# Tokenizer stage and mix stage of an audio tower in one program, with the first mix slice woven into the last batches

## The chip, the core and the metric

The kernel runs on one core of one Trainium2 chip. The metric is device time in microseconds for one execution. "PE" is TensorE, "DVE" VectorE, "ACT" ScalarE, "POOL" GpSimd and "SP" SyncE, which only issues DMAs here.

## What is computed

Input x has 32 sequences of 256 rows with 256 features, all float32. Three blocks follow one another. The first pools an attention down to 64 tokens per sequence, so 2048 tokens in all:

```python
h = tok(x)                                  # 32 x 64 x 256
h = h + attn(layernorm(h))
h = h + ffn(layernorm(h))

def tok(x):
    q, k, v = x @ Wq, x @ Wk, x @ Wv
    w = softmax(q @ k.T / 16)               # 256 x 256 per sequence
    pooled = mean of each 4 rows of w       # 64 x 256
    a = pooled @ v
    return (a - mean(a)) * rsqrt(var(a) + 1e-5) * gamma + beta
```

`attn` is a recurrent block. From the normed tokens and the tokens before them it forms four mixed inputs (each x + xx*(lo + time_maa), lo from a low-rank product with a tanh), from these r, k, v, a gate and three low-rank sigmoids, a key kk normed per head of 16, and decays; then a recurrence runs over the 64 tokens of each sequence, and its output is normed, gated and projected. `ffn` is a mixture of eight experts with two chosen per token.

## The kernel before

The program is a row of stages, each a block in which every engine has its own in-order list of instructions, written by hand, with semaphores between them: `tok_stage`, `mix_stage`, `scan_stage`, `out_stage`, `ffn_stage`. A stage begins when all engines have ended the one before it. The change touches the first two.

**tok_stage** goes over 32 batches (sequences). For batch n, TensorE does g = Wqk x (`g_mm`, L238), the scores (`s_mm`, L247), the pooling of the exponentials (`pool_mm`, L257) and px (`px_mm`, L268); for each pair of batches (16 pairs, 128 tokens) it does attn (`attn_mm`, L276), and later two transposes (`tr_mm`, L284) of the normed tokens. VectorE does the row maximum (L356), the pool weights, and for each pair `moments` (L370 to L373), `norms` (an inverse square root in 14 small dependent links, L66 to L60, and two scalings, L379 and L382), `affine` (L388 to L391) and `copy_xnT` (L395), which puts the transposed normed tokens into `xnT`, the input of the mix stage. A pair's work is spread over the steps of later batches: attn of pair p is normed one step on, z of the pair two batches after that. So after the last batch (n=31) four steps are left in which only this tail runs (`steps`, `range(B - 1, LAST)`).

**mix_stage** goes over 8 slices of 256 tokens (4 sequences, two tiles t of 128 tokens). For a slice s, in the names of the code:

- `shift(s)` on VectorE (L769, L771) takes differences of neighbouring tokens. It needs `xnT` of the slice.
- `low1(s)` on TensorE (L591, L594), `lows(s)` on ScalarE (L677, tanh), `low2(s, groups)` on TensorE (L607): the low-rank product, in four groups g.
- `mixes(s, groups)` on VectorE (L781, L784): the four mixed inputs xm. Three groups are mixed ahead, the fourth one turn later.
- `hidden(s)` on TensorE (L614 to L620) and `hiddens(s)` on ScalarE (L681 to L687).
- `tile(s, t)` on TensorE (L630 to L650): r and gate, k and v, then the sigmoid inputs and kkk (together the tile's second half).
- `tiles(s)` on VectorE (L790) adds kkk and k into kk. `squares(s)` on ScalarE (L721), `norms(s)` on VectorE (L794 to L67), `roots(s)` on GpSimd (L555 to L558, twelve small links) and the root product kk*rn (L814) norm it. b (L816) and the decay (L821) follow.
- `rates`, `keys`, `bonuses` on VectorE (L801 to L803, L809 to L812, L825 to L827), `cumulate` on TensorE (L585), `logs`, `copy_sums`, `exps` and `decays` on ScalarE.
- `products(s)` on GpSimd (L567 to L572) writes what the scan loads; SP stores it.

The engines' orders in a turn s are, for VectorE, the lines below, and for TensorE tile(s,0), low2(s+1, groups 0 to 2), tile(s,1), low2(s+1, group 3), hidden(s+1), cumulate(s), low1(s+2). So low2(s+2) comes after tile(s+1,0).

```python
            for s in range(SLICES):
                tiles(s, s % 2)
                if s < LAST:
                    mixes(s + 1, (3,))
                if s + 2 < SLICES:
                    shift(s + 2)
                if s >= 1:
                    bonuses(s - 1, (s - 1) % 2)
                norms(s)
                rates(s, s % 2)
                keys(s, s % 2)          # ends with the root product and b
                decayed(s)
                if s + 2 < SLICES:
                    mixes(s + 2, range(3))
```

The weights of the mix stage are loaded by SP at the end of the tok stage, behind the loads of the last batches (L205).

## Time and profile before

| | |
|---|---|
| median of 3 runs | 1298.11 us (1297.26 to 1299.21) |
| the profiled execution | 1300.18 us |
| its span | 1298.4 us |
| tok stage | 0 to 233.6 us |
| mix stage | 233.9 to about 422 us |
| scan stage | from 425.7 us |
| TensorE busy | 1039.6 us (80%) |
| VectorE busy | 902.6 us (70%) |
| ScalarE busy | 396.6 us (31%) |
| GpSimd busy | 609.0 us (47%) |

The busy times are sums over stages of different kinds, so they say little of one stage. The timeline gives the instructions of an engine in order of time, with the idle time ahead of one and what ended it in brackets. A few of the same kind in a row stand in one row, with their count and the time from the first start to the last end. A float32 matmul counts as two passes, so that a row with x4 is two matmuls of the code. The windows view gives busy time of each engine in a stretch, and the granted TensorE clock (1.00 is full).

### The profile page before, as it was taken

Reading aid. Unit: us, or ns where it says so; the run is one execution under the profiler, and the core shown is the slowest. Engines: PE = TensorE matmul, PEld = TensorE weight load, DVE = VectorE, ACT = ScalarE, POOL = GpSimd, SP = SyncE. Lnnn points to the kernel's source line nnn. Section 1 sums busy time; section 2 is a strip of 40 time slices with the busy share of each in tenths; the row PEclk is TensorE's granted clock in tenths of the full one; section 3 lists DMA queues with packets and bytes.
Section 4 is the critical chain, followed back from the end, with each engine's and each line's share of the span. In section 5 each row is a group of like instructions: output and inputs, shape, how many; then the busy total and the mean of one; then the engine's idle time right before and its main releaser. Section 6 shows DMA issues by size and latency. Waiting matters only on the chain. (4 is left out here: it accounts for less than half of the span.)

```text
span 1298.4 us, 17153 instructions
## 1 busy us (share of the span) xinstructions
PE 1039.6 (80%) x4608; PEld 754.1 (58%) x4608; DVE 902.6 (70%) x1918; ACT 396.6 (31%) x817; POOL 609.0 (47%) x709
## 2 busy tenths in 40 slices
PE   7999997699994677777777716605999999999994
PEld 6888886476763222222222215504788888888883
DVE  1666676488887699999999958686544554554531
ACT  2333331188876000000000013302443444444431
POOL 0000000046556799999999847336732323233321
PEclk9999998799997899999999955755999999999998
DMA  3322223011121732033330051203633423433113
GB/s 91 96 81 81 88 74 107 1 49 50 74 82 40 116 49 41 8 49 48 48 48 8 0 194 58 73 0 109 202 83 90 126 67 86 129 90 66 25 25 77
DMA packets 108389, 91.90 MB, mean 71 GB/s; under 512 B 55396, under 2 KB 100072, under 8 KB 108200
## 3 DMA queue, kind: packets, MB, share of 16 engines
q1 hardware_dynamic: 91944, 78.54, 21.5%
q0 software_dynamic: 7680, 10.49, 4.9%
q10 hardware_dynamic: 8704, 2.10, 1.0%
q8 instruction: 33, 0.54, 0.2%
q14 instruction: 28, 0.23, 0.1%
HBM read 68.83 MB, written 24.38 MB: 72 GB/s over the span
## 5 line engine op out<-in xcount | busy, mean ns | idle before, releaser
L1760 PE MATMUL ps_ffn<-ffn_w,ffn_xT 128*128 x960 | 235.4, 394 | 3.1 <-DVE ffn_xT L1853 3.1
L1760 PEld LDWEIGHTS ps_ffn<-ffn_w,ffn_xT 128*128 128x128 f32 x960 | 176.3, 190 | 40.9 <-issue 3.8
L1002 PE MATMUL ps_scan<-scan_outer,ident 128*128 128x512 f32 x256 | 137.3, 618 | 76.2 <-DVE scan_outer L1014 76.2
L1032 DVE TENSOR_TENSOR scan_prod<-ps_scan,scan_vec 128x1024 f32<-128x1024 f32 x128 | 155.4, 1214 | 2.1 <-PE ps_scan L1002 1.8
L1859 DVE TENSOR_TENSOR ffn_hid_f<-ps_ffn,ffn_silu 128x512 f32<-128x512 f32 x80 | 55.2, 690 | 128.1 <-PE ps_ffn L1760 74.8
L1002 PEld LDWEIGHTS ps_scan<-scan_outer,ident 128*128 128x128 f32 x256 | 43.4, 189 | 159.5 <-DVE scan_outer L1014 143.4
L999 PE MATMUL ps_scan<-scan_kv,ident 128*128 128x512 f32 x256 | 131.1, 594 | 0.6 <-POOL scan_kv L956 0.6
L956 POOL TENSOR_TENSOR scan_kv<-scan_vec 128x1024 f32<-128x1024 f32 x64 | 128.8, 2014 | 1.1 <-DMA scan_vec<-scan_rows 0.8
L1780 PE MATMUL ps_ffn<-ffn_w,ffn_hid 128*128 x320 | 122.8, 417 | 2.6 <-DVE ffn_hid L1863 1.8
L1709 POOL TENSOR_TENSOR ffn_words<-ident 128x1 f32<-128x1 f32 x40 | 10.0, 250 | 229.8 <-DVE ffn_y_out L1869 221.5
L1371 ACT ACTIVATE out_sq<-out_yc 128x512 f32<-128x512 f32 x8 | 5.0, 630 | 366.1 <-DVE out_yc L1416 366.1
L539 POOL MEMSET mix_zeros<- 4x256 f32 x1 | 0.3, 301 | 231.9 <-POOLq L90 231.9
L1782 PE MATMUL ps_ffn<-ffn_w,ffn_hid 128*128 x320 | 89.9, 281 | 0.0
L1037 DVE TENSOR_REDUCE ps_sa<-scan_prod 128x32 f32<-128x512 f32 x128 | 88.2, 689 | 2.2
L1014 DVE TENSOR_TENSOR scan_outer<-ps_sa,scan_vec 128x512 f32<-128x512 f32 x128 | 87.8, 686 | 2.2
L999 PEld LDWEIGHTS ps_scan<-scan_kv,ident 128*128 128x128 f32 x256 | 46.6, 189 | 65.1 <-issue 63.1
L967 POOL TENSOR_TENSOR scan_part<-scan_prod 128x512 f32<-128x512 f32 x64 | 80.4, 1257 | 3.8 <-DVE scan_prod L1032 2.7
L1863 DVE TENSOR_TENSOR ffn_hid<-ps_ffn,ffn_hid 128x512 fp32r<-128x512 f32 x80 | 55.3, 691 | 37.9 <-ACT ffn_hid L1818 37.4
L1813 ACT ACTIVATE ffn_silu<-ps_ffn 128x512 f32<-128x512 f32 x80 | 47.9, 599 | 109.1 <-PE ps_ffn L1760 109.1
L967 POOL TENSOR_TENSOR scan_part<-scan_part 128x256 f32<-128x256 f32 (+1 forms) x128 | 72.0, 562 | 10.0
L1780 PEld LDWEIGHTS ps_ffn<-ffn_w,ffn_hid 128*128 128x128 f32 x320 | 60.3, 188 | 13.9 <-issue 3.1
L1818 ACT CAST ffn_hid<-ps_ffn 128x512 fp32r<-128x512 f32 x80 | 47.0, 587 | 68.7 <-PE ps_ffn L1769 68.7
(369 smaller groups left out, 2203.3 us busy)
## 6 DMA issues: line engine op xcount, KB each, us to landing
raw<-in_w SPq DMA_DIRECT2D x27, 1024.0 KB, 5.1
scan_vec<-scan_rows SPq DMA_DIRECT2D x28, 320.0 KB, 7.3
tok_xT_in<-in_xT SPq DMA_DIRECT2D x32, 256.0 KB, 2.8
tok_x_in<-in_x SPq DMA_DIRECT2D x32, 256.0 KB, 2.8
scan_rows<-mix_scan SPq DMA_DIRECT2D x8, 768.0 KB, 3.7
scan_rows<-mix_v_raw SPq DMA_DIRECT2D x8, 256.0 KB, 2.1
scan_rows<-mix_scan SPq DMA_DIRECT2D x8, 256.0 KB, 2.2
y_rows<-scan_y ACTq DMA_DIRECT2D x32, 64.0 KB, 5.0
```

The costliest lines, as they stand in the source:

```text
L956: pool.tensor_tensor(kv[:, slot, :].rearrange("p (i h j) -> p i h j", i=HS, h=GH), v, k, ALU.mult).then_inc(kv_ready, 1)
L967: pool.tensor_tensor(dst, src[:, :, :, 0:n], src[:, :, :, n:2 * n], ALU.add).then_inc(part_link, 1)
L999: pe.matmul(ps[:, h, :], c.ident[:], kv[:, tau % 4, h * BANK:(h + 1) * BANK], start=False, stop=False, skip_group_check=True)
L1002: pe.matmul(ps[:, h, :], c.ident[:], outer[:, h, :], start=False, stop=True, skip_group_check=True).then_inc(added[h], 1)
L1014: dve.tensor_tensor(outer[:, h, :].rearrange("p (i h j) -> p i h j", h=GH, j=HS), u.unsqueeze(3).to_broadcast(shape), b.unsqueeze(1).to_br ...
L1032: dve.tensor_tensor(prod[:, tau % 4, h].rearrange("p m (i e) -> p m i e", e=GC), state, vecs, ALU.mult).then_inc(prod_ready[h], 1)
L1037: dve.tensor_reduce(sa[:, h, 0:HALF_I * GH], prod[:, tau % 4, h, 1, :].rearrange("p (r j) -> p r j", j=HS), AX_X, ALU.add).then_inc(sa_lin ...
L1760: last = pe.matmul(ps_up[:, s % 2, m, :], xT[:, t % 2, a, k, :], w13[:, bass.ds(slots[t], 1), m, b, k, h * HN:(h + 1) * HN].rearrange("p o ...
L1780: pe.matmul(ps_y, hid[:, s % 2, HI, f, :], of.rearrange("p o h e -> p (o h e)"), start=(h == 0 and f == 0), stop=False)
L1782: last = pe.matmul(ps_y[:, 0:E], hid[:, s % 2, LO, f, :], of[:, :, HI, :].rearrange("p o e -> p (o e)"), start=False, stop=(h == 1 and f = ...
L1859: dve.tensor_tensor(hid_f[:, s % 2], ps_up[:, s % 2, W3], silu[:, s % 2], ALU.mult).then_inc(hid_f_done, 1)
L1863: dve.tensor_tensor(hid[:, s % 2, LO], ps_hid[:, s % 2], hid[:, s % 2, HI], ALU.subtract).then_inc(hid_lo_done, 1)
```

## The change

Both stages become one block, `tok_mix_stage`.

- **Order at the join.** The batch loop's tail of steps is gone. Behind the last scores TensorE has low1 of slice 0, and between it and low2, hidden and low1 of slice 1 stand the last pool, px and attn matmuls. VectorE mixes slice 0 and shifts slice 1, and then does norms, affine and moments of the last two pairs. ScalarE copies attn of the last two pairs to SBUF (`copy_attn`), so that they are normed from there.
- **The last transposes.** Those of pairs 13, 14 and 15 come behind tile(0,0), tile(1,0) and tile(2,0) on TensorE, into half a bank of kkk (`ps_late`). Their copies into `xnT` come on VectorE ahead of the mixing of slice 1, and behind `keys` of turns 0 and 1. The second half of tile(s,1) in turns 0, 1 and 2 waits for these copies (`tr_copied`). The last scaling of z (norms(16)) is in turn 0 of VectorE.
- **Order in a turn.** The root product and b are a function of their own, `scaled`, and come behind the mixing of slice s+2, with `decayed` behind them. `norms` and `exps` of the mix stage are now called `key_norms` and `factors`.
- **Weights.** The 14 loads of mix weights are issued ahead of the loop over batches.
- **Memory.** The tok stage's buffers lie in parts of `raw[2]`, `gate` and `bonus` that the mix stage writes later. The mix stage's PSUM banks are turned round: low-rank results in banks 0 to 2, tiles in 3 to 7.

```diff
@@ SP
             load_x(1, 1)
+            for name, src, shape in MIX_WEIGHTS:
...
+                sp.dma_start(c.mix_w[name][:], of).then_inc(c.mix_w_in, 16)
             with sp.Fori(1, B // 2) as i:
@@ tile(s, t) on TensorE
                     wait(pe, cum_read, s)
+                    if s == 0:
+                        pe.wait_ge(attn_copied, 2)
+                        pe.wait_ge(tr_copied, PAIRS - 3)
+                elif s < 3:
+                    pe.wait_ge(tr_copied, PAIRS - 2 + s)
                 wait(pe, z_read, j)
@@ TensorE
+            steps(pe, step)
+            s_mm(B - 1, 1)
+            pool_mm(B - 2, 0)
+            px_mm(B - 2, (B - 2) // 2, 0)
...
             low1(0)
-            low2(0, range(4))
+            pool_mm(B - 1, 1)
+            low2(0, range(3))
+            px_mm(B - 1, (B - 1) // 2, 1)
+            low2(0, (3,))
+            attn_mm(PAIRS - 1, last_pair=True)
             hidden(0)
             low1(1)
             for s in range(SLICES):
                 tile(s, 0)
+                if s < 3:
+                    tr_mm(PAIRS - 3 + s, ps_late, xn_last if s == 1 else xn)
@@ ScalarE
+            steps(act, step)
+            copy_pooled(B - 2, 0)
+            exps(B - 1, 1)
+            copy_attn(PAIRS - 2)
+            copy_px(B - 2, PAIRS - 1, 0)
...
             lows(0)
+            copy_pooled(B - 1, 1)
+            copy_px(B - 1, PAIRS, 1)
+            copy_attn(PAIRS - 1)
             hiddens(0)
@@ VectorE
+            steps(dve, step, tok_chain, 2 + 2 + RSQRT_LINKS + 2 + 2 * 3)
+            row_max(B - 1, 1)
...
             shift(0)
+            pool_weights(B - 1, 1)
             mixes(0, range(4))
             shift(1)
+            dve.wait_ge(attn_copied, 1)
+            norms(PAIRS - 2, attn=attn_sb[:, 0, :])
+            affine(PAIRS - 2)
+            dve.wait_ge(attn_copied, 2)
+            moments(0, attn_sb[:, 1, :])
+            norms(PAIRS - 1, attn=attn_sb[:, 1, :], to=xn_last[:])
+            affine(PAIRS - 1)
+            copy_xnT(PAIRS - 3, ps_late)
             mixes(1, range(3))
...
-                norms(s)
+                key_norms(s)
                 rates(s, s % 2)
                 keys(s, s % 2)
-                decayed(s)
+                if s == 0:
+                    norms(PAIRS, first=False)
+                if s < 2:
+                    copy_xnT(PAIRS - 2 + s, ps_late)
                 if s + 2 < SLICES:
                     mixes(s + 2, range(3))
+                scaled(s, s % 2)
+                decayed(s)
```

The order on TensorE at the join. Before, from the last scores (L247; L257 pools, L268 is px, L276 attn, L284 the transposes) to low1 of slice 0:

```order
L247 MATMUL ps_tok<-tok_xT_in,tok_g_sb 128x256 x4
L257 MATMUL ps_tok<-tok_pool_r,tok_probs 128x32 x4
L268 MATMUL ps_tok<-tok_pooled,tok_x_in 128x64 x4
L257 MATMUL ps_tok<-tok_pool_r,tok_probs 128x32 x4
L284 MATMUL ps_tok<-ident,tok_xn 128x128 x2
L268 MATMUL ps_tok<-tok_pooled,tok_x_in 128x64 x4
L276 MATMUL ps_tok<-tok_wv,tok_px_sb 128x256 x2
L284 MATMUL ps_tok<-ident,tok_xn 128x128 x4
L90 UNCONDITIONAL_BRANCH
L578 UNCONDITIONAL_BRANCH
L591 MATMUL ps_mix<-xnT,mix_maa_w 128x256 x2
L594 MATMUL ps_mix<-mix_xx,mix_maa_w1x 128x256 x2
```

And now, to the first hidden matmul of slice 0 (L391 scores, L401 pools, L412 px, L445 and L448 low1, L461 low2, L423 attn, L468 hidden; `gate`, `bonus` and `raw` are the arrays in which the tok stage's buffers now lie):

```order
L391 MATMUL ps<-gate 128x256 x4
L401 MATMUL ps<-tok_pool_r,raw 128x32 x4
L412 MATMUL ps<-bonus,raw 128x64 x4
L445 MATMUL ps<-xnT,mix_maa_w 128x256 x2
L448 MATMUL ps<-mix_xx,mix_maa_w1x 128x256 x2
L401 MATMUL ps<-tok_pool_r,raw 128x32 x4
L461 MATMUL ps<-mix_lo,mix_maa_w 128x256 x6
L412 MATMUL ps<-bonus,raw 128x64 x4
L461 MATMUL ps<-mix_lo,mix_maa_w 128x256 x2
L423 MATMUL ps<-bonus 128x256 x2
L468 MATMUL ps<-mix_xm,mix_w_a 128x256 x2
```

The last batch's matmuls now stand between those of slice 0, and the three pairs of transposes have left this place.

The order on VectorE at the join. Before, from the last scaling of z (L382) to the first mixing step:

```order
L382 TENSOR_SCALAR tok_xn<-tok_z,tok_mean_var,tok_rstd 128x256
L395 TENSOR_SCALAR xnT<-ps_tok 128x2x128
L90 UNCONDITIONAL_BRANCH
L757 UNCONDITIONAL_BRANCH
L833 TENSOR_SCALAR mix_maa_w1x<-mix_maa_w,mix_maa 128x128 x2
L769 TENSOR_TENSOR mix_xx<-xnT 128x4x63 x2
L771 TENSOR_SCALAR mix_xx<-xnT 128x4 x2
L781 SCALAR_TENSOR_TENSOR mix_xm_tmp<-ps_mix,mix_maa,mix_xx 128x256 x2
L784 TENSOR_TENSOR mix_xm<-mix_xm_tmp,xnT 128x512
```

And now, from the row maximum of the last batch (L706; L714 to L716 are its pool weights, L769 and L772 the mixing):

```order
L706 TENSOR_REDUCE tok_mx<-ps 128x2
L707 TENSOR_SCALAR tok_neg_mx<-tok_mx 128x2
L840 TENSOR_SCALAR mix_maa_w1x<-mix_maa_w,mix_maa 128x128 x2
L757 TENSOR_TENSOR mix_xx<-xnT 128x4x63 x2
L759 TENSOR_SCALAR mix_xx<-xnT 128x4 x2
L714 RECIPROCAL tok_row_inv<-tok_row_sum 128x2
L715 TENSOR_SCALAR tok_pool_r<-tok_pool_w,tok_row_inv 128x32
L716 TENSOR_SCALAR tok_pool_r<-tok_pool_w,tok_row_inv 128x32
L769 SCALAR_TENSOR_TENSOR mix_xm_tmp<-ps,mix_maa,mix_xx 128x256 x2
L772 TENSOR_TENSOR mix_xm<-mix_xm_tmp,xnT 128x512
```

The small links of the last norms, which stood ahead of the first of these rows before, now come behind the mixing of slice 0 and the shift of slice 1.

The order on VectorE in a turn, turn 1. Before, from the last key product (L812) over root product, b and decay to the addition into kk (L790):

```order
L812 TENSOR_TENSOR mix_k<-mix_k_raw,mix_t 128x512
L814 TENSOR_TENSOR mix_kk<-mix_kk,mix_rn 128x512
L816 SCALAR_TENSOR_TENSOR mix_b_raw<-mix_kk,mix_am_sig 128x512
L821 TENSOR_TENSOR mix_k<-mix_k,mix_wm 128x512
L781 SCALAR_TENSOR_TENSOR mix_xm_tmp<-ps_mix,mix_maa,mix_xx 128x256 x2
L784 TENSOR_TENSOR raw<-mix_xm_tmp,xnT 128x512
L781 SCALAR_TENSOR_TENSOR mix_xm_tmp<-ps_mix,mix_maa,mix_xx 128x256 x2
L784 TENSOR_TENSOR raw<-mix_xm_tmp,xnT 128x512
L781 SCALAR_TENSOR_TENSOR mix_xm_tmp<-ps_mix,mix_maa,mix_xx 128x256 x2
L784 TENSOR_TENSOR raw<-mix_xm_tmp,xnT 128x512
L790 TENSOR_TENSOR mix_kk<-ps_mix,mix_k_raw 128x512
```

And now (L800 the last key product, L745 the copy of the transposes, L804 root product, L806 b, L811 decay, L778 the addition into kk):

```order
L800 TENSOR_TENSOR mix_k<-mix_k_raw,mix_t 128x512
L745 TENSOR_SCALAR xnT<-ps 128x2x128
L769 SCALAR_TENSOR_TENSOR mix_xm_tmp<-ps,mix_maa,mix_xx 128x256 x2
L772 TENSOR_TENSOR raw<-mix_xm_tmp,xnT 128x512
L769 SCALAR_TENSOR_TENSOR mix_xm_tmp<-ps,mix_maa,mix_xx 128x256 x2
L772 TENSOR_TENSOR raw<-mix_xm_tmp,xnT 128x512
L769 SCALAR_TENSOR_TENSOR mix_xm_tmp<-ps,mix_maa,mix_xx 128x256 x2
L772 TENSOR_TENSOR raw<-mix_xm_tmp,xnT 128x512
L804 TENSOR_TENSOR mix_kk<-mix_kk,mix_rn 128x512
L806 SCALAR_TENSOR_TENSOR mix_b_raw<-mix_kk,mix_am_sig 128x512
L811 TENSOR_TENSOR mix_k<-mix_k,mix_wm 128x512
L778 TENSOR_TENSOR mix_kk<-ps,mix_k_raw 128x512
```

The root product, b and the decay have moved behind the three mixing steps.

## Rows read from the trace of the kernel before

**Rows 1.** Timeline, VectorE, join: start, us, engine line operation, [idle before <- releaser]

```profile
210.53 0.69 DVE L356 TENSOR_REDUCE tok_mx<-ps_tok 128x2 f32<-128x512 f32 x1 [0.44 <-PE ps_tok L247]
...
221.49 0.43 DVE L370 BATCH_NORM_STATS2 tok_stats<-ps_tok 128x6 f32<-128x256 f32 x1 [1.48 <-PE ps_tok L276]
...
222.37 0.17 DVE L66 TENSOR_SCALAR tok_nwt<-tok_var_eps 128x2 int32<-128x2 int32 x1
...
225.61 0.40 DVE L382 TENSOR_SCALAR tok_xn<-tok_z,tok_mean_var,tok_rstd 128x256 f32<-128x256 f32 x1
...
227.14 0.41 DVE L388 TENSOR_TENSOR tok_h_tmp<-tok_attn_n,tok_gamma 128x256 f32<-128x256 f32 x1
...
228.91 0.42 DVE L391 TENSOR_TENSOR h<-tok_h_tmp,tok_beta 128x256 f32<-128x256 f32 x1
...
233.22 0.42 DVE L395 TENSOR_SCALAR xnT<-ps_tok 128x256 f32<-128x256 f32 x1 [0.78 <-PE ps_tok L284]
...
241.14 0.88 DVE L781 SCALAR_TENSOR_TENSOR mix_xm_tmp<-ps_mix,mix_maa,mix_xx 128x256 f32<-128x256 f32 x2 [5.52 <-PE ps_mix L607]
...
248.52 0.23 DVE L771 TENSOR_SCALAR mix_xx<-xnT 128x4 f32<-128x4 f32 x2
...
258.83 0.88 DVE L781 SCALAR_TENSOR_TENSOR mix_xm_tmp<-ps_mix,mix_maa,mix_xx 128x256 f32<-128x256 f32 x2 [10.08 <-issue]
...
263.82 0.68 DVE L790 TENSOR_TENSOR mix_kk<-ps_mix,mix_k_raw 128x512 f32<-128x512 f32 x1
```

**Rows 2.** Timeline, TensorE, the same stretch

```profile
211.71 1.07 PE L268 MATMUL ps_tok<-tok_pooled,tok_x_in 128*128 128x64 f32 x8 [0.40 <-issue]
...
235.91 2.04 PE L591 MATMUL ps_mix<-xnT,mix_maa_w 128*128 128x256 f32 x4 [2.73 <-POOL mix_tri L548]
...
239.90 1.16 PE L607 MATMUL ps_mix<-mix_lo,mix_maa_w 32*128 32x256 f32 x12 [0.53 <-ACT mix_lo L677]
...
257.62 1.15 PE L607 MATMUL ps_mix<-mix_lo,mix_maa_w 32*128 32x256 f32 x12
```

**Rows 3.** Timeline, VectorE, start of mix turn 1

```profile
283.14 0.68 DVE L790 TENSOR_TENSOR mix_kk<-ps_mix,mix_k_raw 128x512 f32<-128x512 f32 x1
```

**Rows 4.** Timeline, VectorE, mix turn 3

```profile
324.28 0.68 DVE L790 TENSOR_TENSOR mix_kk<-ps_mix,mix_k_raw 128x512 f32<-128x512 f32 x1
...
333.93 0.69 DVE L812 TENSOR_TENSOR mix_k<-mix_k_raw,mix_t 128x512 f32<-128x512 f32 x1
...
336.76 1.67 DVE L814 TENSOR_TENSOR mix_kk<-mix_kk,mix_rn 128x512 f32<-128x512 f32 x1 [2.14 <-POOL mix_rn L558]
...
339.68 0.87 DVE L781 SCALAR_TENSOR_TENSOR mix_xm_tmp<-ps_mix,mix_maa,mix_xx 128x256 f32<-128x256 f32 x2
...
344.82 0.68 DVE L790 TENSOR_TENSOR mix_kk<-ps_mix,mix_k_raw 128x512 f32<-128x512 f32 x1
```

**Rows 5.** Windows, one turn: length, busy PE PEld DVE ACT POOL, PEclk, DMA, GB/s

```profile
324.30:344.80 20.50, 18.91 (x93) 14.09 (x92) 17.65 (x34) 16.57 (x34) 11.39 (x16) 1.00 0.18 65
```

**Rows 6.** Timeline, TensorE, mix turn 3

```profile
327.56 1.13 PE L591 MATMUL ps_mix<-xnT,mix_maa_w 128*128 128x256 f32 x4
...
334.34 1.15 PE L607 MATMUL ps_mix<-mix_lo,mix_maa_w 32*128 32x256 f32 x12
```

**Rows 7.** Timeline, ScalarE, mix turn 3

```profile
325.00 0.63 ACT L721 ACTIVATE mix_sq<-mix_kk 128x512 f32<-128x512 f32 x1 [2.65 <-DVE mix_kk L790]
```

**Rows 8.** Timeline, GpSimd, last product of turn 3

```profile
342.52 1.77 POOL L572 TENSOR_TENSOR mix_scan<-mix_k,mix_cum 128x512 f32<-128x512 f32 x1
```

**Rows 9.** One line (L825), VectorE: duration ns min/median/max, first and last start

```profile
L825 DVE TENSOR_TENSOR mix_t<-mix_t,mix_k x8: 679/686/1633, 286.0 to 416.7; 128x512 f32<-128x512 f32 x8
```

**Rows 10.** Timeline, SyncE's queue, start of the program

```profile
4.85 0.43 SPq L184 DMA_DIRECT2D tok_x_in<-in_x  x1
...
17.48 4.99 SPq L178 DMA_DIRECT2D tok_xT_in<-in_xT  x2
```

**Rows 11.** Windows, two us in mix turn 6, columns as in rows 5

```profile
396.00:398.00 2.00, 1.77 (x4) 1.50 (x5) 0.46 (x1) 2.00 (x6) 1.67 (x6) 0.50 0.00 0
```

More of the change, by code:

```diff
@@ L193, in _ @@
             load_x(1, 1)
-            with sp.Fori(1, B // 2) as i:
-                for load in (load_xT, load_x):
-                    for par in range(2):
-                        load(2 * i + par, par)
             for name, src, shape in MIX_WEIGHTS:
@@ new lines, in norms @@
+            def norms(p, first=True, second=True, attn=ps_attn, to=xn):
+                inverse_sqrt(dve, tok_chain, rstd[:], nwt[:], var_eps[:])
+                if first:
+                    dve.tensor_scalar(attn_n, attn, mean_var[:, 0, 0:1], rstd[:, 0:1], ALU.subtract,
+                                      ALU.mult).then_inc(attn_read, 1)
+                if second:
+                    dve.tensor_scalar(to, z, mean_var[:, 1, 0:1], rstd[:, 1:2], ALU.subtract,
+                                      ALU.mult).then_inc(xn_ready, 1)
```

544 lines of the change are left out of this document (264 added, 280 removed).

## Prediction

> **What bounds the kernel now.** I read the page's slices first, then the timeline of each engine where the first stage ends (205 to 265 us), then one turn of the mix stage on all engines, then the sync queue. The first stage runs 32 batches, one every 6.3 us, and its last score matmul goes out at 208.6. What follows up to 263.82 is a tail and a head with one chain: [rows 1] shows VectorE. From 221.49 on it does the layer norms of pairs 14 and 15 one after the other, ending the stage with the copy of 233.22; only then the mix stage begins, waits 5.52 us for TensorE, mixes slice 0 from 241.14 to 248.75, and waits 10.08 us until slice 1 can be mixed at 258.83. [rows 2] shows TensorE: almost nothing between 212.8 and 235.9. So two half-empty stretches stand one behind the other, each with work that doesn't need the other.
>
> I count the mix turns from K(s), the start of the addition into kk (L790). Turn 0 ends at K(1)=283.14 [rows 3]; there are eight turns. A turn in the middle [rows 4]: 20.54 us from K(3)=324.28 to K(4)=344.82, with one wait of VectorE, 2.14 us, for the inverse roots that GpSimd refines. [rows 5] gives all engines in that stretch: TensorE 18.91 busy of 20.50, VectorE 17.65 (it also has the small gaps between links), ScalarE 16.57, clock 1.00, which is the 2.4 GHz level. So VectorE with its root wait sets the turn, and TensorE is only 1.6 us behind.
>
> **The change, part by part.**
>
> *1. Overlap at the join.* The last score matmul, row maximum and px matmuls stay where they were; TensorE has the px matmuls of batch 30 behind it at 211.71+1.07=212.78 [rows 2]. There it now starts low1(0). Its first half takes 0.97. Meanwhile VectorE does the row maximum of batch 31 (from 210.53 [rows 1], 0.9 us) and then maa_w1x with shift(0), at most 2.2 us (the old stage ended at 233.64, and low1 could go at 235.91), so until 213.6 at the latest; the second half ends near 214.7, tanh (0.4) near 215.1, the pool matmuls of batch 31 (0.9) near 215.5, and low2(0) follows. From low2's first matmul to VectorE's first mixing step are 241.14-239.90=1.24 us. So VectorE mixes slice 0 from 216.8 instead of 241.14.
>
> VectorE is then the chain. Four mixing steps and shift(1): 248.75-241.14=7.6, to 224.4. Then the tail: norms(14) 226.01-222.37=3.64; affine(14) 229.33-227.14=2.19; moments of pair 15 222.33-221.49=0.84; norms(15) 3.64; affine(15) 2.19; the copy of xnT 0.43 [rows 1]. Sum 12.9, to 237.3. The first three mixing steps of slice 1 take 263.82-258.83=4.99. So K(0)=242.3 against 263.82: **21.5 us** earlier. What covers the rest: from low2(0) over hidden(0), low1(1) and tile(0,0) to low2(1) TensorE took 257.62-239.90=17.7 before; from 215.5 that is 233.2, one transpose (0.45) later 233.7, and low2(1) is wanted at 236.1. So it is done 2.4 us early. The new wait in tile(0,1) (for the copy at 237.3) holds TensorE's second half of that tile until 237.5, with low2(1,3), hidden(1) and cumulate(0) queued behind it; they don't start earlier than the mixing of slice 1 allows anyway. The two copies of attn on ScalarE (0.4 each) lie in its long idle time, and nothing is charged for them.
>
> *2. Turn 0 takes on work.* norms(16) is 14 links and one scaling, 3.64 less the 0.46 of the first scaling, 3.2; one copy of xnT is 0.43. Against that, turn 0 waited 2.18 for the logarithm on ScalarE; I take 1.4 of this back, since the hidden matmuls are ready relative to K(0) sooner. Turn 0 goes from 283.14-263.82=19.32 to about 21.5, so K(1)=263.8: **19.3 us** earlier. Bounds: 17.9 with no wait taken back, 20.1 with all of it.
>
> *3. The root product goes behind the next slice's mixing (turns 1 to 5).* The 2.14 us wait falls away, since mixing takes 344.82-339.68=5.14 and the roots have long come. What is late next is TensorE: mixing slice s+2 needs low2(s+2), which stands behind tile(s+1,0). In the old turn low2 goes out at 334.34=K+10.06 [rows 6], and this is a chain: kk at K, ScalarE's square at K+0.72 [rows 7], its hidden activations, low1 at 327.56=K+3.28, then 6.78 us of TensorE without a gap. VectorE is ready at 334.62=K+10.34 [rows 4], but mixing can only start at K+10.06+1.24=K+11.30. Then 5.14 of mixing and 339.68-336.76=2.92 for the root product, b and the decay: the turn is 19.36 instead of 20.54. That gives back 1.18, not 2.14. Bounds: TensorE's own 18.91 on the short side, 20.54 on the long side, since VectorE could lose as much as it gains. I take 19.36, to which the chain is nearest. Turn 1 has one more transpose (0.45) ahead of low2, so 0.75; turns 2 to 5 give 4x1.18=4.7. Turns 6 and 7 mix nothing further and stay as they are. Sum of the part: **5.4 us**.
>
> *4. What the later product does to GpSimd.* b and the decayed key come 5 us later in a turn, and the three products behind them with it. They end at 342.52+1.77=344.29 [rows 8], 7.53 after the root product's start; now that is K(s+1)+4.6. GpSimd's next work, the roots of the same turn, is asked for only after the bonus step and the key norms in VectorE's list, some 6 us into the turn, so its queue has room. But these products now run beside shift and the bonus step, both with two SBUF inputs. The bonus multiplication takes 0.68 in most turns, and 1.63 at most, in the last turn, where a product runs beside it [rows 9]. One such hit, 0.95, just fits into VectorE's slack of 0.96 a turn, so I charge nothing. The Trainium skill says in "SBUF — State Buffer", section "Who interferes with whom", that a VectorE instruction with two SBUF inputs and a GpSimd instruction that reads SBUF exclude each other for their whole length. The row agrees. By it every one of the four steps of rival A can be held, and the sum would be some 14 us smaller; by the row alone it stays as it is.
>
> *5. Weights ahead of the batch loop.* SP had issued its start by 5.3 and next issued at 17.48 [rows 10]. An issue takes about 0.5 us with its gap, 14 of them 7, so they fit into the 12 us, and their 2.1 MB move while the queue has nothing else to carry. Taken as 0; if xT of batch 2 comes late, up to 2 us, once.
>
> *6. Buffers and banks.* Same sizes and shapes, other addresses; 0. One program instead of two saves the 0.33 at the branch, which is in part 1.
>
> Sum: 19.3+5.4=**24.7 us**. The profiled execution has 1300.18 (span 1298.4); it would be 1275.5. The median of the runs shown, 1298.11, is 2.1 lower, so the forecast is **1273.5 us**, faster by 1.9%. About 0.2% (2.6 us) is what a measurement of this kernel can tell from no change. With the bounds of parts 2, 3 and 5 its own range is 1269 to 1278.
>
> **Rivals.**
>
> A. *The ports eat the reorder.* Between K and K+4.6 VectorE has four steps with two SBUF inputs (the fourth mixing addition, shift, the two bonus multiplications). If each is held 0.95 us, that is 3.8 a turn, less the slack of 0.96: 2.85 in turns 1 to 5, 14 us, so 1287.7; if about half are held, the reorder just breaks even and the time is 1279. For: the 1.63. Against: in the old order the products ran beside mixing, and there VectorE lost only some 0.2 a turn while GpSimd's products grew from 1.27 to 1.77. Chance 0.17 for 1278 to 1288.
>
> B. *TensorE is the shorter chain.* If low1's gate on ScalarE moves with it, a turn falls to TensorE's 18.91: 5x0.45=2.2 more. With the whole wait of turn 0 taken back 0.8 more, so 1270.5; with a faster join 1267. Chance beyond 1269: 0.1.
>
> C. *The join doesn't overlap as planned.* TensorE is at half clock there, since it waits a lot between 216 and 225; then low1(1) and tile(0,0) take up to 6 us longer, and with the 2.4 us of room slice 1's mixing starts up to 4 us after 237.3. So 1273.5 to 1277.5; inside the forecast's range.
>
> D. *Slower: the clock.* Behind a wait in turn 6 TensorE is at the 1.2 GHz level (0.50) [rows 11]. If the new wait for low2 or for tr_copied put whole turns at 1.2 GHz, each would cost TensorE's 18.91 again. The gain of 24.7 is gone after 1.3 turns; two turns give 1273.5+37.8=1311. The Trainium skill says in "TensorE: Matmul & The Clock Gate", section "HAM oscillation — how this bites in real kernels", that a pause in every tile can bring the clock down each time. Against: TensorE pauses 1.6 us a turn now and is at 1.00 all through [rows 5], and will pause less. Chance 0.04.
>
> E. *It doesn't do what it says.* TensorE, ScalarE and VectorE orders are written by hand and do show the interleaving, so only a wait that I misread would undo it, for instance low1(0) held by the weights; the loss ends near no change. Chance 0.02.
>
> **Chances.** Forecast 0.67 (1269 to 1278), A 0.17, B 0.10, D 0.04, E 0.02. The range that leaves out no more than 2 in 10 is 1268 to 1283. Faster by over 0.2%: 0.94; within: 0.02; slower: 0.04.
>
> **What would show it.** VectorE's first mixing step near 217 and three norms' worth of small links directly behind shift(1); K(0) near 242 and K(1) near 264; turns 2 to 5 at 19.4 with no wait for GpSimd ahead of the root product, but about 1 us for TensorE ahead of mixing; turns 6 and 7 as before; the scan stage's length unchanged; clock 1.00 in turns 1 to 5. The prediction is wrong if the turns stay at 20.5 or more, if K(0) lies beyond 246, or if the batch loop's step of 6.3 us changes.

## The result: 1.65 to 1.93% faster

Three series, each against runs of the kernel before on the same chip:

| series | median us (range, runs) | before, median us | ratio, 95% interval |
|---|---|---|---|
| first | 1277.8 (1275.4 to 1278.9, 3) | 1297.68 | 0.9835 [0.9810, 0.9861] |
| same_again | 1273.99 (1271.86 to 1276.81, 5) | 1298.58 | 0.9816 [0.9797, 0.9835] |
| same_b | 1275.21 (1272.79 to 1277.4, 5) | 1301.0 | 0.9807 [0.9784, 0.9829] |

One more execution of the first series took 2160.32 us, far from all others, and is left out. By these ratios the savings are 21.4 (18.0 to 24.7), 23.9 and 25.1 us. The forecast was 24.7 us, a ratio of 0.981, so the time came out as forecast. Its parts did not all: the one on turns 1 to 5 gave half of what was forecast.

The profiled execution of the first series has 1275.4 us, span 1273.7. The two spans (1298.4 and 1273.7) split up like this, K(s) being the start of the addition into kk (L778 in the new kernel) as in the prediction:

| stretch | before | after | difference | forecast |
|---|---|---|---|---|
| start to last scores matmul | 208.60 | 205.03 | -3.57 | 0 |
| last scores to K(0) | 55.22 | 32.74 | -22.48 | -21.5 |
| turn 0 | 19.32 | 20.87 | +1.55 | +2.2 |
| turns 1 to 5 | 102.74 | 100.02 | -2.72 | -5.4 |
| turn 6 | 16.70 | 16.85 | +0.15 | 0 |
| K(7) to the end | 895.82 | 898.19 | +2.37 | 0 |

The sum is -24.70, the forecast's own number, and that it fits to the last digit is luck: the first and the last row change from one execution to the next (below), and the touched stretches together give -23.5.

**The join.** The timeline of VectorE of the changed kernel, from the last scores' maximum to K(0); these rows answer to [rows 1]:

```profile
206.96 0.69 DVE L706 TENSOR_REDUCE tok_mx<-ps 128x2 f32<-128x512 f32 x1 [0.44 <-PE ps L391]
...
212.96 0.88 DVE L769 SCALAR_TENSOR_TENSOR mix_xm_tmp<-ps,mix_maa,mix_xx 128x256 f32<-128x256 f32 x2 [3.39 <-PE ps L461]
...
220.34 0.24 DVE L759 TENSOR_SCALAR mix_xx<-xnT 128x4 f32<-128x4 f32 x2
...
232.46 0.42 DVE L745 TENSOR_SCALAR xnT<-ps 128x256 f32<-128x256 f32 x1
232.79 0.86 DVE L769 SCALAR_TENSOR_TENSOR mix_xm_tmp<-ps,mix_maa,mix_xx 128x256 f32<-128x256 f32 x2
...
237.77 0.68 DVE L778 TENSOR_TENSOR mix_kk<-ps,mix_k_raw 128x512 f32<-128x512 f32 x1
```

One wait is left, 3.39 us ahead of the first mixes of slice 0. From there to K(0) every row follows the last: mixes, shift(1), the two late norms, the copy, the mixes of slice 1. The waits of 5.52 and 10.08 us of [rows 1] are gone.

**A turn in the middle.** First all engines in turns 2, 3 and 4 (windows; the columns of [rows 5]), then VectorE and GpSimd in turn 3, which starts at K(3)=298.79:

```profile
278.60:298.80 20.20, 19.67 (x95) 14.24 (x95) 19.45 (x35) 16.78 (x34) 11.28 (x17) 1.00 0.17 65
298.80:318.70 19.90, 18.86 (x92) 13.83 (x90) 19.15 (x34) 16.78 (x34) 11.18 (x17) 1.00 0.18 67
318.70:338.70 20.00, 19.20 (x93) 14.02 (x93) 19.25 (x34) 16.78 (x34) 11.28 (x17) 1.00 0.18 67
```

```profile
298.79 0.68 DVE L778 TENSOR_TENSOR mix_kk<-ps,mix_k_raw 128x512 f32<-128x512 f32 x1
299.39 0.87 DVE L769 SCALAR_TENSOR_TENSOR mix_xm_tmp<-ps,mix_maa,mix_xx 128x256 f32<-128x256 f32 x2
300.29 1.49 DVE L772 TENSOR_TENSOR mix_xm<-mix_xm_tmp,xnT 128x512 f32<-128x512 f32 x1
301.70 1.81 DVE L757 TENSOR_TENSOR mix_xx<-xnT 128x252 f32<-128x252 f32 x2
...
310.31 0.69 DVE L800 TENSOR_TENSOR mix_k<-mix_k_raw,mix_t 128x512 f32<-128x512 f32 x1
311.03 0.88 DVE L769 SCALAR_TENSOR_TENSOR mix_xm_tmp<-ps,mix_maa,mix_xx 128x256 f32<-128x256 f32 x2
...
313.68 1.48 DVE L772 TENSOR_TENSOR raw<-mix_xm_tmp,xnT 128x512 f32<-128x512 f32 x1
...
316.81 0.69 DVE L804 TENSOR_TENSOR mix_kk<-mix_kk,mix_rn 128x512 f32<-128x512 f32 x1
...
318.74 0.68 DVE L778 TENSOR_TENSOR mix_kk<-ps,mix_k_raw 128x512 f32<-128x512 f32 x1
```

```profile
298.35 1.65 POOL L358 TENSOR_TENSOR mix_scan<-mix_b_raw,mix_cum 128x512 f32<-128x512 f32 x1 [3.69 <-DVE mix_b_raw L806]
299.97 1.26 POOL L359 TENSOR_TENSOR mix_scan<-mix_kk,mix_cum 128x512 f32<-128x512 f32 x1
301.20 1.71 POOL L361 TENSOR_TENSOR mix_scan<-mix_k,mix_cum 128x512 f32<-128x512 f32 x1
...
313.34 1.26 POOL L356 TENSOR_TENSOR mix_scan<-mix_q_raw,mix_cum 128x512 f32<-128x512 f32 x1
```

Read the two timelines beside each other. VectorE waits for nothing: its 34 operations are busy 19.15 of 19.90 us and the rest is small gaps. Neither GpSimd's roots nor TensorE's low2 holds it. But three rows are long. The fourth mixing addition (L772 at 300.29) takes 1.49 in place of 0.69: it starts behind the A product's start at 299.97 and is released near that product's end. The shift's two operations at 301.70 take 1.81 in place of 0.74: the K product runs. The addition at 313.68 takes 1.48: the q product runs. Together 0.80+1.07+0.79=2.7 us a turn. In return the root product takes 0.69 where [rows 4] had 1.67.

### The profile page after: what moved, and what is told of

Same layout as the page of the kernel before. It is cut to its first block and busy times, and to the rows that moved or that the text cites. A ratio compares the mean times of both kernels' runs of the same rounds, so it can differ in the third digit from the quotient of the medians.

```text
span 1273.7 us, 17146 instructions
## 1 busy us (share of the span) xinstructions
PE 1033.3 (81%) x4608; PEld 748.5 (59%) x4608; DVE 910.9 (72%) x1918; ACT 398.5 (31%) x819; POOL 608.6 (48%) x709
## 5 line engine op out<-in xcount | busy, mean ns | idle before, releaser
L344 POOL TENSOR_TENSOR mix_rt<-mix_rn 128x32 f32<-128x32 f32 x24 | 11.5, 477 | 264.4 <-DVE mix_rn L67 263.1
```

## The experiments

**Does the time hold, and is the start part of it?** The changed kernel, unchanged, twice:

> The changed kernel once more, unchanged, against the one before. Theory: of the 24.7 us between the two profiled executions 3.6 belong to the start (the second group of eight first matmuls took 3.78 us in the profile of before and 1.99 us in that of after), and this is chance of the execution, not the change; the change itself is worth 21 to 22 us (join 22.5, turn 0 -1.6, turns 1 to 5 +2.7, scan start -1.9), so the median comes out at 0.983 to 0.985 of before, about 1276 to 1279 us. Where this profile has the first groups of matmuls at 3.7 us, its last scores matmul stands near 208.6 us; where it has them at 2.0, near 205. Rival: the start is faster because of the change; then the profile again shows 2.0 us groups and the last scores near 205.0, and before's own shows 3.7. By the prediction's sum (24.7) the ratio would be 0.981.

> The changed kernel once more, unchanged, as the reference of the runs beside it on the same chip. Two profiles of it agree: turns 1 to 5 of 19.94 to 20.20 us, the turns 0 to 6 together 137.3 to 137.7 us, last scores matmul to first combined key 32.7 us. Expected: the same within 0.3 us; the ratio to before 0.980 to 0.985; the second group of first matmuls at 2.0 or 3.8 us by chance.

The ratios are in the table. The profiles of same_again and same_b have their last scores matmul at 207.74 and 206.75, and last scores to K(0) of 32.72 and 32.74. TensorE's second group of matmuls, in the timelines of before, the first series and same_b, one line each:

```profile
9.09 3.78 PE L238 MATMUL ps_tok<-tok_xT_in,tok_wqk 128*128 128x256 f32 x8 [0.78 <-DVE tok_wqk L349]
```

```profile
8.96 1.99 PE L382 MATMUL ps<-gate,bonus 128*128 128x256 f32 x8 [0.78 <-DVE bonus L699]
```

```profile
8.96 3.78 PE L382 MATMUL ps<-gate,bonus 128*128 128x256 f32 x8 [0.78 <-DVE bonus L699]
```

The same eight matmuls take 1.99 or 3.78 us in the same kernel. Over the profiles of all runs the last scores stood between 204.9 and 209.4 us, and the old first stage (order_alone, below) had them at 205.74. So the 3.57 us of the start lie within what one execution differs from the next, and nothing shows that the change made them: the rival fell. But these matmuls are not the whole of it, as my theory had it. In same_again they took 1.99 us as well, and its last scores stood at 207.74 all the same, not near 205; there the mean granted clock was 0.58 from 32 to 36 us. The theory's ratio, 0.983 to 0.985, was too high too: 0.9816 and 0.9807 are nearer to the 0.981 of the prediction's sum. The stretch behind K(7) was 894.4 to 898.2 us long in all runs but thin_products (892.5), so the 2.37 us there lie within the same spread. Not every turn is free of it: same_b's turn 1 took 21.33 where same_again's took 19.94, at a mean granted clock of 0.92.

**What is the reordering worth?** Undone in the changed kernel (order_back, VectorE's list):

```diff
                 keys(s, s % 2)
+                scaled(s, s % 2)
+                decayed(s)
...
                     mixes(s + 2, range(3))
-                scaled(s, s % 2)
-                decayed(s)
```

> The changed kernel with one part undone: the root product, the b product and the decayed key stand ahead of the three mixes of the slice after next again, as before the change. It prices the reordering alone. Theory from the two traces (ports give part of it back): turns 1 to 5 go back from 20.0 to about 20.5 us, turns 0 and 6 hardly move: 2.5 to 3.5 us slower than the changed kernel. The prediction's part 3 (turns of 19.36, ports free): 5.4 us slower. The prediction's rival A (every one of four hits paid in full): 1.7 us slower. In its profile GpSimd's q product stands beside the root product again, which takes 1.6 us in place of 0.7, and VectorE waits about 1.1 to 2.1 us for the roots in each turn.

And done alone in the kernel before, with keys() split as in the change:

```diff
                 keys(s, s % 2)
-                decayed(s)
                 if s + 2 < SLICES:
                     mixes(s + 2, range(3))
+                scaled(s, s % 2)
+                decayed(s)
```

> The kernel before with the reordering alone (root product, b product and decayed key behind the three mixes of the slice after next), first stage and mix stage still apart. Theory: 2.5 to 3.5 us faster than before (ratio about 0.9977), turns of about 20.0 us; the prediction's part 3: 5.4 us faster (0.9958), turns of 19.4 us; rival A: 1.7 us faster (0.9987), turns of about 20.2 us.

order_back: 1280.48 us, ratio 0.9861 [0.9842, 0.9880], 6.5 us above same_again. order_alone: 1297.3 us, ratio 0.9999 [0.9988, 1.0009], so between 1.6 us faster and 1.2 slower. The two intervals of order_back and same_again leave 1 to 11 us between them, so the times alone decide between none of the three numbers; the profile's turns 0 to 6 are 7.3 us longer, more than any of them. For order_alone only rival A's is at the edge of the interval. One reason covers both: I had counted turns 1 to 5 only. Those came about as in theory. order_alone's took 19.94 us each, 3.0 less in all, and order_back's turns 2 to 5 2.0 more than same_again's. The rest is mostly turn 0. Alone, the reordering makes it 1.35 longer (20.67, TensorE busy all of it). In the changed kernel, with it undone, turn 0 is 4.35 longer (25.22 against 20.87), most of it since the last pair's norm then stands beside GpSimd's products. Its first links, VectorE and GpSimd of order_back:

```profile
253.26 0.68 DVE L811 TENSOR_TENSOR mix_k<-mix_k,mix_wm 128x512 f32<-128x512 f32 x1
253.86 1.23 DVE L66 TENSOR_SCALAR tok_nwt<-tok_var_eps 128x2 int32<-128x2 int32 x1
255.12 1.20 DVE L67 TENSOR_SCALAR tok_rstd<-tok_nwt 128x2 int32<-128x2 int32 x1
256.36 1.18 DVE L57 TENSOR_TENSOR tok_nwt<-tok_rstd 128x2 f32<-128x2 f32 x1
```

```profile
253.42 1.65 POOL L358 TENSOR_TENSOR mix_scan<-mix_b_raw,mix_cum 128x512 f32<-128x512 f32 x1 [1.35 <-DVE mix_b_raw L806]
255.03 1.27 POOL L359 TENSOR_TENSOR mix_scan<-mix_kk,mix_cum 128x512 f32<-128x512 f32 x1
256.25 1.26 POOL L361 TENSOR_TENSOR mix_scan<-mix_k,mix_cum 128x512 f32<-128x512 f32 x1
```

Three operations on two columns, 0.17 to 0.22 us elsewhere, take 1.2 each, and each ends just behind the end of a product. That is 3.06 us, less the 1.03 that one such operation lost in same_again; the root product beside the q product adds 1.05 (1.73 against 0.68), and a longer wait for the logarithm (2.18 against 0.96) 1.22: 4.30 of the 4.35. The 1.22 need not be the order's: two profiles of one kernel, late_ak and late_ak_2 below, have 0.96 and 2.18 as well, and the longer wait goes with a lower clock over the join. So about 3.1 us of turn 0 are the order's. Turn 1 adds 1.95: TensorE was busy only 0.85 of the 4 us from 256 to 260, and from 262 to 268 its granted clock was 0.50. In same_b, whose turn 1 was long too, it had been busy 2.66 of 4 us, as in the first series (2.68), where the clock stayed at 1.00; so whether order_back's 1.95 are chance or come from the longer pause is open. Turn 6 gives back 1.0.

**Are the weights ahead of the loop free?** In the change they cost nothing. Put back behind SyncE's batch loop (the body of the loads unchanged):

```diff
             load_x(1, 1)
-            for name, src, shape in MIX_WEIGHTS:
...
             with sp.Fori(1, B // 2) as i:
                 for load in (load_xT, load_x):
...
+            for name, src, shape in MIX_WEIGHTS:
```

> The changed kernel with the loads of the mix weights put back behind the batch loop, where they were before. Theory: the start does not depend on them (the clock of the first matmuls is chance), so the last scores matmul stands at 205 or at 208.6 us by chance; but the weights now are asked for only when the last input loads have been issued, some 10 us before the first mixes want them, so the join waits for them: the weight loads took about 6 us in the trace of before, at most 5 us slower, more likely 0 to 3. Rival (the weights ahead of the loop made the start faster): the last scores matmul goes back to 208.6 in the profile and the time rises by 3.6 us besides.

1284.76 us, ratio 0.9913 [0.9890, 0.9935]: 10.8 above same_again, where I gave 5 at most and 3.6 more for the rival. The profile puts 8.5 of it in the join: last scores to K(0) grew from 32.72 to 41.26. The last scores stood at 207.30, inside the spread of the changed kernel's own profiles, so nothing speaks for the rival. VectorE and TensorE of that run:

```profile
217.50 0.48 DVE L841 TENSOR_SCALAR mix_maa_w1x<-mix_maa_w,mix_maa 128x128 f32<-128x128 f32 x2 [7.38 <-DMA mix_faaaa<-in_faaaa]
```

```profile
218.13 2.04 PE L446 MATMUL ps<-xnT,mix_maa_w 128*128 128x256 f32 x4 [6.65 <-DVE mix_maa_w1x L841]
219.97 1.82 PE L449 MATMUL ps<-mix_xx,mix_maa_w1x 128*128 128x256 f32 x4
```

The step waits 7.38 us for the last of 14 loads, and behind that idle time TensorE is slower: the four matmuls take 2.04 where the changed kernel had 1.08. So the early loads are free by themselves, and without them the join would lose over a third of its gain.

**Is it the interweaving or the deferred norms?** In join_serial slice 0's first shift and mixes stand behind the last batch and the norms again; TensorE and ScalarE alike finish the last batch before low1(0) and lows(0). VectorE's list:

```diff
-            shift(0)
             pool_weights(B - 1, 1)
-            mixes(0, range(4))
-            shift(1)
             dve.wait_ge(attn_copied, 1)
...
             affine(PAIRS - 1)
+            shift(0)
+            mixes(0, range(4))
+            shift(1)
             copy_xnT(PAIRS - 3, ps_late)
```

> The changed kernel with the interweaving at the join undone: the last batch's pooling, its three matmul groups, the norms of the last pairs (inverse roots, scaling, moments) stand ahead of the first shift and mixes of slice 0 on TensorE, ScalarE and VectorE; the norm of the last pair and the three last copies stay in the turns. Theory (the mixes of slice 0 are worth the VectorE work that they are moved ahead of): 11.8 us of norms stand ahead of mixes that now start 3.7 us after the last scores' maximum; of these TensorE's and ScalarE's chain behind the mixes (15.6 us from the last mixing of slice 0 to the first combined key) hides part, so the first combined key comes 5 to 8 us later and the time rises by as much. Rival (the interweaving is worth nothing since VectorE's work up to the first combined key is the same in any order and bounds it): less than 2 us. The prediction's part 1 puts the whole join at 21.5 us without a split.

1289.1 us, ratio 0.9916 [0.9897, 0.9935]: 13.9 above same_b, nearly twice the upper end of the theory. Last scores to K(0) is 45.57, and turn 0 is 1.7 us longer as well. Its windows over that stretch show what I had left out:

```profile
205.70:223.50 17.80, 10.15 (x49) 8.18 (x48) 14.48 (x68) 2.62 (x10) 0.00 (x0) 0.69 0.05 15
223.50:237.50 14.00, 11.20 (x32) 6.69 (x32) 7.09 (x16) 2.05 (x6) 0.00 (x0) 0.55 0.00 0
237.50:251.30 13.80, 13.35 (x71) 10.38 (x71) 5.04 (x10) 6.30 (x15) 0.00 (x0) 1.00 0.02 6
```

TensorE idles 6.11 us for the shift, and then runs the whole chain of slice 0 with the clock mostly at its lower level (mean 0.55). Of the join's 22.5 us some 12.8 come from the interweaving (32.74 against 45.57). Part of that is the clock: in the changed kernel it is at 0.50 for some 3 us of the join or, in same_again, not at all. No run prices this part by itself, nor splits the other 9.7 us between the late transposes and the late last norm, the early weights and the stage boundary that is gone.

**What bounds the turn?** First norms_first, the key norms ahead of the shift:

```diff
+                key_norms(s)
                 if s + 2 < SLICES:
                     shift(s + 2)
                 if s >= 1:
                     bonuses(s - 1, (s - 1) % 2)
-                key_norms(s)
```

> The changed kernel with the sums and the guess of the key norms moved ahead of the shift of the slice after next and the bonuses, in every turn. Theory (VectorE bounds turns 1 to 5, and what it loses there are operations that start beside a GpSimd product): the shift now starts when the K product has ended and takes 0.75 in place of 1.81 us for its two; the q product moves some 3.5 us earlier and takes its hit with it or loses it. So turns 1 to 5 go from 20.0 to 19.0 to 19.3 us, 3.5 to 5 us less in all. Rival (TensorE's chain from low1 to low2 bounds the turn at 19.36 or above, as the prediction had it): turns of 19.4 to 19.9, a TensorE wait of up to 0.5 us ahead of the mixes. Rival (the roots on GpSimd lengthen, as they run beside the bonus multiplications, and VectorE's hits only move): no change.

Then thin_products, the b product cut as shown, A and K alike. The kernel leaves out all but 16 of 256 columns of these three arrays, and zeroes them once at the start:

```diff
-                pool.tensor_tensor(scan[:, par, :, SCAN_B, :], b_raw[:], cum[:, 1], ALU.mult)
+                pool.tensor_tensor(scan[:, par, :, SCAN_B, 0:16], b_raw[:, :, 0:16], cum[:, 1, :, 0:16], ALU.mult)
```

> The changed kernel with GpSimd's three products b, A and K cut from 256 columns of each tile to 16 (most of these arrays is left out and stays at the zeros that are written once at the start; the q product is whole). It prices the hits of these three products and shows what bounds the turn without them. Theory: the fourth mixing addition takes 0.69 in place of 1.49 and the shift 0.75 in place of 1.81 us, so turns 1 to 5 fall by 1.87 us to 18.1 if nothing else bounds them; if TensorE's chain of the prediction (mixes at 11.3 us behind the combined key) is real, they stop at 19.36 + 0.8 (the hit of the q product that is left) less what lies ahead of it, 19.2 to 19.4, with a TensorE wait ahead of the first of the three mixes of 0.5 to 1.2 us. Rival (products do not disturb VectorE): 20.0 as now. The extra zeroing at the start costs nothing or up to 4 us if it is waited for.

thin_products: 1266.6 us, ratio 0.9748 [0.9722, 0.9774]; turns 1 to 5 of 19.48, 18.31, 19.46, 18.32, 19.47. Its turn 3, K(3)=298.27, on VectorE:

```profile
299.77 0.69 DVE L774 TENSOR_TENSOR mix_xm<-mix_xm_tmp,xnT 128x512 f32<-128x512 f32 x1
300.38 0.74 DVE L759 TENSOR_TENSOR mix_xx<-xnT 128x252 f32<-128x252 f32 x2
...
309.97 0.88 DVE L771 SCALAR_TENSOR_TENSOR mix_xm_tmp<-ps,mix_maa,mix_xx 128x256 f32<-128x256 f32 x2 [1.36 <-PE ps L463]
310.88 1.53 DVE L774 TENSOR_TENSOR raw<-mix_xm_tmp,xnT 128x512 f32<-128x512 f32 x1
```

The two held rows are short again (0.69 and 0.74), the q product's hold is left (1.53), and now VectorE does wait for TensorE, 1.36 us. In turn 2 (K=279.96) the mixes start at 291.35, K+11.39; the prediction's chain says K+11.30. So the chain was real, and the products' holds had covered it. The turns alternate by who starts first: in turn 2 the addition starts at 292.26 and the q product at 292.28, and the addition takes 0.69 and the product 1.80; in turn 3 the q product starts 0.28 us ahead of the addition, which then takes 1.53.

norms_first: 1275.57 us, ratio 0.9807 [0.9783, 0.9832], no different from same_b. The shift's two operations took 0.79, about as expected, but turns 2 to 5 still took 19.7 (turn 1 took 21.60 at a mean clock of 0.92), and VectorE waits again:

```profile
302.70 0.67 DVE L782 TENSOR_REDUCE mix_ss<-mix_sq 128x32 f32<-128x512 f32 x1
303.40 0.54 DVE L783 TENSOR_SCALAR mix_ss<-mix_ss 128x32 f32<-128x32 f32 x1
...
304.28 0.79 DVE L757 TENSOR_TENSOR mix_xx<-xnT 128x252 f32<-128x252 f32 x2
...
312.59 0.88 DVE L769 SCALAR_TENSOR_TENSOR mix_xm_tmp<-ps,mix_maa,mix_xx 128x256 f32<-128x256 f32 x2 [1.13 <-PE ps L461]
```

From the shift's end (305.29) to the mixes are 7.30 us: low1's second half, tile(s+1,0), low2. In the changed kernel it is 311.03-303.67=7.36, so there both bounds meet at K+12.24: the held shift makes low2 late, and the held rows make VectorE late, by the same amount. The rival with TensorE's chain won here, though with a wait of 1.13 us where it allowed 0.5.

**A version without the two holds.** From this follows that the A and K products should not run before the shift is done. In late_ak GpSimd waits for it:

```diff
                 pool.tensor_tensor(scan[:, par, :, SCAN_B, :], b_raw[:], cum[:, 1], ALU.mult)
+                if s + 3 < SLICES:
+                    pool.wait_ge(xx_ready, s + 4)
                 pool.tensor_tensor(scan[:, par, :, SCAN_A, :], kk[:, par], cum[:, 2], ALU.mult)
```

> The changed kernel with one more wait on GpSimd: the A and K products wait until the shift of the slice after next is done (in the turns that have one), so that neither the fourth mixing addition nor the shift starts beside them. Theory (an operation of VectorE that starts beside a product is held to the product's end; the fourth mixing addition and the shift are held on the way to low1, low2 and the mixes): low1 gets its shift 1.9 us earlier, so the mixes could start at 11.3 us behind the combined key in place of 12.2; but the two products now stand beside the bonus multiplications, and hold those, up to 0.8 us each, on VectorE's own sum. Turns 1 to 5 of 19.0 (one short hit) to 19.8 us (two full ones), so 1 to 5 us less in all. Rival (the hits cost VectorE the same wherever they fall, and VectorE alone bounds): 19.95 as now.

> As the run before, and with the key norms' sum and guess ahead of the shift and the bonuses (norms_first). Theory: the sum over the squares, a reduction, reads one operand and was not held beside a product; the shift comes 1.2 us later than in late_ak, at about 4.4 us behind the combined key, and low1's second half waits for it about as it does now. Turns of 19.2 to 19.7 us; not better than late_ak by more than 0.3 us a turn. Rival: below 19.0, if the holds vanish.

late_all has the same wait one line higher, ahead of the b product:

> The changed kernel with all three products b, A and K behind the shift of the slice after next. Theory: the three products of 1.26 us each then stand beside both bonus multiplications, the key norms' small operations and the rates: two to four holds of up to 1.2 us, each small operation being held to a product's end as the small norm operations were in order_back (1.2 us for one of 0.17), so turns of 19.5 to 20.5 us, no better than now. Also the K product ends near 7.7 us behind the combined key, where ScalarE's exponentials want the factors' buffer. Rival (only operations of 512 columns with two operands in SBUF are held): 19.0 to 19.6 us.

> The kernel of late_ak once more, unchanged, since its interval (0.9767 to 0.9804) and those of the changed kernel (0.9797 to 0.9835, 0.9784 to 0.9829) touch. Theory: turns 1 to 5 of 18.65 to 18.9 us again, the turns 0 to 6 together 131.3 us against 137.3, and a ratio to before of 0.976 to 0.980, 4 to 6 us below the changed kernel's 1274 to 1275 us. Rival (the gain of the turns is given back behind them, or was chance): the turns as before the wait, or a ratio of 0.981 or above.

| run | median us | ratio | turn 0, us | turns 1 to 5, us |
|---|---|---|---|---|
| late_ak | 1270.37 | 0.9786 [0.9767, 0.9804] | 20.87 | 18.65 to 18.86 |
| late_ak_2, the same | 1267.12 | 0.9755 [0.9742, 0.9768] | 22.13 | 18.63 to 18.73 |
| late_ak_norms | 1270.51 | 0.9789 [0.9771, 0.9806] | 22.06 | 19.36 to 19.44 |
| late_all | 1273.13 | 0.9800 [0.9779, 0.9820] | 21.99 | 19.66 to 19.73 |

late_ak beats both kernels: in its two series it is 2.1 and 2.5% faster than before, the change 1.7 to 1.9%. The first interval still touches the changed kernel's, the second lies below all of them, and both profiles have turns 1 to 5 over 6 us shorter. Windows over its turns 3 and 4, and VectorE and GpSimd in turn 3 (K=298.69):

```profile
298.70:317.30 18.60, 18.60 (x94) 14.17 (x93) 17.27 (x34) 16.56 (x35) 11.59 (x17) 1.00 0.19 71
317.30:336.00 18.70, 18.70 (x94) 14.27 (x93) 17.40 (x35) 16.66 (x35) 11.68 (x17) 1.00 0.19 71
```

```profile
300.19 0.69 DVE L774 TENSOR_TENSOR mix_xm<-mix_xm_tmp,xnT 128x512 f32<-128x512 f32 x1
300.80 0.74 DVE L759 TENSOR_TENSOR mix_xx<-xnT 128x252 f32<-128x252 f32 x2
...
301.61 0.68 DVE L817 TENSOR_TENSOR mix_t<-mix_t,mix_k 128x512 f32<-128x512 f32 x1
302.32 0.69 DVE L818 TENSOR_REDUCE mix_rk<-mix_t 128x32 f32<-128x512 f32 x1
303.05 0.92 DVE L819 TENSOR_TENSOR bonus<-mix_v_raw,mix_rk 128x512 f32<-128x512 f32 x1
303.89 0.67 DVE L784 TENSOR_REDUCE mix_ss<-mix_sq 128x32 f32<-128x512 f32 x1
304.60 0.54 DVE L785 TENSOR_SCALAR mix_ss<-mix_ss 128x32 f32<-128x32 f32 x1
```

```profile
301.78 1.64 POOL L361 TENSOR_TENSOR mix_scan<-mix_kk,mix_cum 128x512 f32<-128x512 f32 x1 [1.87 <-DVE mix_xx L761]
303.38 1.72 POOL L363 TENSOR_TENSOR mix_scan<-mix_k,mix_cum 128x512 f32<-128x512 f32 x1
```

The holds did not just move: they shrank from 1.87 to 0.24+0.36 us, for now the bonus product is under way when A starts (A waits, 1.64), and the two reductions stand beside A and K unharmed. The q product's hold fell from 0.79 to 0.19 as well. TensorE is busy in all of 18.60 us and is the bound. My range for late_ak (19.0 to 19.8) was too high since I had counted on longer holds.

late_ak_norms and late_all came in the ranges that I gave for their turns. In their profiles the turns are 0.7 and 1.0 us longer than late_ak's; the times of late_ak_norms and late_ak can't be told apart. VectorE is held there too (L791 takes 1.75 in place of 0.68 in late_ak_norms, and a small operation 1.19 in late_all), but behind these holds it still waits for TensorE's low2, 0.70 and 0.40 us, so they are not what sets the turn. ScalarE is: its exponentials write the buffer that the products read, and wait for the K product, which now ends later; late_all's expectation names this wait. ScalarE in late_ak_norms, turn 3:

```profile
310.66 1.28 ACT L651 ACT_TABLE_LOAD   x1 [1.45 <-POOL mix_scan L363]
```

In late_all the same wait is 1.44, in late_ak 0.21. The tanh stands behind the exponentials in ScalarE's order, and low2 waits for it, 0.49 us in late_ak_norms and 0.76 in late_all, where in late_ak it doesn't wait.

Turn 0 took 1.3 us more in late_ak_2 than in late_ak, the same kernel, so that its turns 0 to 6 took 132.35 us and not the 131.3 expected. TensorE's clock at the join tells them apart; windows from 8 to 20 us behind the last scores, late_ak first:

```profile
215.60:227.60 12.00, 10.14 (x40) 7.70 (x40) 10.91 (x35) 2.98 (x8) 0.00 (x0) 0.86 0.01 2
217.40:229.40 12.00, 10.14 (x33) 7.23 (x33) 10.91 (x35) 2.59 (x7) 0.00 (x0) 0.72 0.00 1
```

K(0) stands 32.7 us behind the last scores in both, so the join covers the lower clock, but in turn 0 VectorE waits 2.18 us for the logarithm in place of 0.96. The profiles of late_ak_norms, late_all and order_back, at 0.50 over the join for as long as late_ak_2 (some 6 us), have waits of 1.85 to 2.18; the three of the changed kernel have 0.95 or 0.96.

## Why the prediction was right, and where it wasn't

1. *Join, 21.5 us.* Measured 22.5. The first mixes stand 7.93 us behind the last scores matmul (8.2 forecast), and 24.8 us ahead of K(0) (25.5 forecast). join_serial shows what carries more than half of it. Rival C came in part. The mean clock over the join was 0.95, 1.00 and 0.95 in the three profiles of the changed kernel, but in the first and in same_b it was at 0.50 for some 3 us (in the first around 217 to 219), inside the stretch that the rival named. The room that the prediction counted covered it: K(0) is at 32.7 us in all three. Where it lasted some 6 us (late_ak_2) there are 1.2 us more of waiting, and in turn 0.
2. *Turn 0, 2.2 us longer.* Measured 1.55, but not by the sum's terms. The wait for the logarithm fell from 2.18 to 0.95, so 1.2 of it was taken back where I took 1.4, and one link of the norm was held by a product (1.18 us), 1.0 more. Against these stand two terms that I had not: the old turn 0 had a root product of 1.74 us, which takes 0.68 now, and a wait of 0.46 for low2 that is gone.
3. *Turns 1 to 5, 5.4 us.* Measured 2.7. This is the step that failed, together with part 4. The turn came out as 12.24+5.78+1.93=19.95 where I had 11.30+5.14+2.92=19.36. The first term is the holds on the fourth addition and on the shift; the chain of the prediction, K+11.30, is in thin_products at K+11.39. The second is the q product, which moved from the root product onto a mixing addition. The third is 0.99 too long, since I read the root product's 1.67 us as its own length, and it was a hold as well. The TensorE wait that I announced for the profile is not there, since VectorE itself comes late.
4. *"One such hit just fits into the slack, so I charge nothing".* Wrong in count and in place: 2.7 us of holds a turn, two of them on the way to low2, which had no slack. The sentence on the Trainium skill's "SBUF — State Buffer", section "Who interferes with whom", stood there, and by it four steps could be held; of these the addition and the shift were, the bonus multiplications not, since no product ran by then. The rows agree with the rule, with its order of start above all: whoever starts first keeps the port. The b product of 1.65 at 298.35 started beside a decay (L811) that had begun at 298.19 and took its usual 0.69; the addition at 300.29 started behind the A product and took 1.49. I priced by one row, [rows 9], and not by who starts when. The three products end about where the prediction put them (K+4.1 for K+4.6), but the hold by the q product, which moved beside the mixing, was in no term. Rival A had the right mechanism and too large a size: 14 us less; it was 2.7 less.
5. *Weights, 0.* Right as a cost. That without the early loads the join is 8.5 us longer I had not seen.
6. *Buffers and banks, 0.* Right as far as the rows show: outside the holds every VectorE operation of turn 3 has its old length.

Rivals B, D and E did not come: VectorE had no wait for TensorE, and in the three profiles of the changed kernel the mean clock of turns 1 to 5 was 1.00, but for same_b's turn 1 (0.92, 1.4 us). The total held because the miss of 2.7 us met 1.0+0.65 us of pessimism in parts 1 and 2, which is luck too, and chance at the ends of the program did the rest in the profiled execution.

What stays open: why order_alone's time shows so little of the 1.9 us that its turns 0 to 6 gain in the profile, and what makes the clock fall in one execution and not in the next, at the start, at the join and in turn 1.

## What to carry to other kernels

When work is moved on one engine, write down which instruction of the other engine will run beside each of its neighbours, and who starts first; a duration that looks like an operation's own may be a hold that the move removes or creates. When GpSimd has slack, let it wait for the end of VectorE's steps on the critical chain, and start beside a reduction or a step that already runs; but not for so long that a third engine waits for it, as ScalarE did in late_all. And when a step is brought forward, bring its loads forward first: here the new join was worth 22.5 us with the weights in place and 14.0 without.
